# Nodes of a graph network on 128 partitions instead of 125, and transfers of 125 or 127 partitions in two pieces

**Trace summary.** How to read it: one execution, slowest core, us unless ns; L and a number is a source line. 1 busy time by engine, 2 the same in 40 slices (tenths; PEclk the granted TensorE clock), 3 DMA queues, 4 the chain that set the end, 5 groups by cost and what they waited for, 6 DMA issues and landing times.

```text
span 8338.5 us, 58562 instructions
## 1 busy us (share of the span) xinstructions
PE 3058.7 (37%) x15033; PEld 1667.3 (20%) x15033; DVE 5644.0 (68%) x10811; ACT 2268.4 (27%) x6585; POOL 5438.2 (65%) x5372
## 2 busy tenths in 40 slices
PE   3777656666500000100000010000036777667777
PEld 1333333333200000000000000000023443334343
DVE  5666646667577777767787768878875565456554
ACT  0000000000155545335555425555530000000000
POOL 4777767777466666556666646666647666666666
PEclk8777767778655555555555555555557887778787
DMA  2333323333244444444444434444423233223332
GB/s 79 96 98 98 96 78 95 98 94 100 85 139 140 141 140 140 122 127 140 142 142 139 137 105 143 140 139 143 141 60 96 94 98 95 84 91 98 96 95 88
DMA packets 372529, 932.47 MB, mean 112 GB/s; under 512 B 107837, under 2 KB 140807, under 8 KB 372185
## 3 DMA queue, kind: packets, MB, share of 16 engines
q0 software_dynamic: 220208, 517.27, 22.5%
q1 hardware_dynamic: 151977, 411.38, 13.2%
HBM read 521.42 MB, written 406.65 MB: 111 GB/s over the span
## 4 chain that ended last, share of the span: by engine, by line
issue 21%; POOL 20%; another core or an unknown queue 19%; DVE 17%; PE 15%; ACT 3%; DMA 3%; SPq 2%; DVEq 1%; POOLq 0%
POOL arena L1702 20%; PE banks_ps L1431 7%; DVE work L814 4%; PE cin_ps L1431 3%; DVE pair_ps L774 2%; PE cout_ps L1431 2%; DVE pair_ps L771 2%; DVE work L810 1%; DMA arena<-table,near_idx 1%; DVE UA L776 1%; DVE outs L681 1%; PE banks_ps L1384 1%; PE banks_ps L1420 1%; DVE work L697 1%
## 5 line engine op out<-in xcount | busy, mean ns | idle before, releaser
L1702 POOL DMA_INDIRECT arena<-table,near_idx x5002 | 5049.2, 1009 | 2234.4 <-issue 1544.3
L1431 PE MATMUL banks_ps<-arena,work 125*128 125x384 bf16 x6750 | 1429.6, 363 | 484.6 <-issue 408.4
L1408 PE MATMUL cin_ps<-ident,tails 128*128 128x128 f32 x9 | 2.7, 438 | 3708.5 <-DVE tails L938 3708.5
L1181 ACT ACTIVATE arena<-banks_ps,tile_base 125x128 bf16<-125x128 f32 x432 | 158.6, 367 | 3499.7 <-remote 2175.1
L697 DVE TENSOR_TENSOR work<-arena 125x640 bf16<-125x640 bf16 x1890 | 914.1, 484 | 58.5 <-issue 37.0
L1431 PEld LDWEIGHTS banks_ps<-arena,work 125*128 125x128 bf16 x6750 | 697.2, 106 | 1128.6 <-issue 737.2
L814 DVE TENSOR_TENSOR_SCAN work<-banks_ps,work 128x1024 f32<-128x1024 f32 x336 | 769.6, 2290 | 11.5
L771 DVE COPY_PREDICATED pair_ps<-near_late,pair_ps 128x896 f32<-128x896 uint8 x336 | 368.4, 1096 | 574.2 <-remote 285.5
L1408 PEld LDWEIGHTS cin_ps<-ident,tails 128*128 128x128 f32 x9 | 1.5, 212 | 3710.7 <-DVE tails L938 3710.7
L681 DVE SCALAR_TENSOR_TENSOR outs<-outs,same,arena 128x128 f32<-128x128 f32 x1568 | 544.1, 347 | 280.9 <-DMA arena<-table,near_idx 224.0
L681 DVE SCALAR_TENSOR_TENSOR outs<-outs,fence,arena 128x128 f32<-128x128 f32 x1568 | 544.7, 347 | 143.9 <-DMA arena<-table,near_idx 102.6
(11 more groups left out here) (241 smaller groups left out, 5054.8 us busy)
## 6 DMA issues: line engine op xcount, KB each, us to landing
rows_plain<-outs SPq DMA_DIRECT2D x448, 448.0 KB
rows_att<-outs SPq DMA_DIRECT2D x336, 504.0 KB
arena<-table,near_idx POOLq DMA_INDIRECT x5002
table<-arena SPq DMA_DIRECT2D x18, 500.0 KB
qtable<-arena SPq DMA_DIRECT2D x33, 250.0 KB
table<-H SPq DMA_DIRECT2D x24, 250.0 KB
arena<-qtable,near_idx POOLq DMA_INDIRECT x168
arena<-rows_plain,last_i POOLq DMA_INDIRECT x100, 3.3
```

The costliest lines, as they stand in the source:

```text
L1431: ins = pe.matmul(pick_bank[u], hot_src[k][u][:, t, :], parts3[:, :, t, :], start=(t == 0), stop=(t == NB - 1))
L1702: pool.indirect_dma_start(dst, None, tab, bass.IndirectOffsetOnAxis(ap=idx, axis=0))\
```

**Starting point.**

- time, median of 3 runs: 8341.11 us (8340.7 to 8341.98)
- profiled execution: 8340.14 us, its span 8338.5 us
- busy: VectorE, GpSimd, TensorE, ScalarE: 5644.0, 5438.2, 3058.7, 2268.4 us
- edge gathers (128 rows): 5002 instructions, mean 1009 ns
- node gathers (125 rows), plain and attention: 100 of mean 1214 ns, 75 of mean 1237 ns
- hardware queue (loads and stores of SyncE): 151977 packets, 411.38 MB, 13.2% of 16 engines' span
- software queue (GpSimd's gathers): 220208 packets, 517.27 MB, 22.5%
- granted TensorE clock, mean: 0.654 of full speed

**Computes.**

```python
edge_index = jnp.stack([src, dst])
h = relu(layernorm(x)); x = x + sage(h)      # twice: segment_sum(h[src], dst) / degree @ Wl + b + h @ Wr
h = relu(layernorm(x)); x = x + conv(h)      # twice: softmax over edges of q[dst] . k[src], times v[src], summed
h = relu(layernorm(x)); x = x + graph(h)     # once: attention with a bias by edge type, then Wo, norm, gelu MLP, norm
h = relu(layernorm(x)); x = x + gin(h)       # twice: (h + segment_max(h[src], dst)) @ W + b
```

**Patch.** Nodes are laid on all 128 partitions, still 25 per partition, so that 75 slots at the end (three partitions) are empty. The three spare partitions of the node rows are filled with the first 75 nodes; tables in memory have 3200 rows. Input and output still have 3125 rows, so loads and stores of them cover 125 partitions and go as two pieces, 112 and 13 partitions. The loads of 127 partitions go as 112 and 15. The histogram of degrees gets 50 rows of 64 instead of 49.

```diff
--- before.py
+++ after.py
@@ -37,8 +37,11 @@
 HEADS = 8
 CH = D // HEADS
 TYPES = 8
-NP = 125
-NB = N // NP
+NB = 25
+NX = N // NB
+NP = P
+NODES = NP * NB
+EVEN = 112
 GROUP = 7
 RING = 4
 LOOPS = 28
@@ -51,7 +54,7 @@
 FULL = E // STEPS
 REST = E - FULL * STEPS
 LO = 64
-HI = -(-(N + 1) // LO)
+HI = NODES // LO
 AW = D + 2 * HEADS
 PER_BANK = 4
 BLOCKS = [(b, min(b + PER_BANK, NB)) for b in range(0, NB, PER_BANK)]
@@ -146,8 +149,8 @@
             return nc.dram_tensor(name, shape, dt, kind="Internal").ap()
 
 
-        table = {k: dram(f"table{k}", [N, 2 * D if KINDS[k] == ATT else D]) for k in range(PASSES)}
-        qtable = {k: dram(f"qtable{k}", [N, 2 * D]) for k in range(PASSES) if KINDS[k] == ATT}
+        table = {k: dram(f"table{k}", [NODES, 2 * D if KINDS[k] == ATT else D]) for k in range(PASSES)}
+        qtable = {k: dram(f"qtable{k}", [NODES, 2 * D]) for k in range(PASSES) if KINDS[k] == ATT}
         rows = {SUM: dram("rows_plain", [EPAD, D]), ATT: dram("rows_att", [EPAD, AW])}
         rows[MAX] = rows[SUM]
         dst_unsorted = dram("dst_unsorted", [EPAD], I32)
@@ -241,7 +244,7 @@
         kvq = arena[0:NP, NB * AW:NB * AW + QBUF * PER_BANK * 3 * D].rearrange(
             "p (s i f) -> p s i f", s=QBUF, f=3 * D)
         T1 = outs[:, 0:NB * D].rearrange("p (i f) -> p i f", f=D)
-        aT = work[:, 0:N]
+        aT = work[:, 0:NODES]
         T2 = work[:, NB * D:2 * NB * D].rearrange("p (i f) -> p i f", f=D)
         KN = KEEP[:, :].rearrange("p (i f) -> p i f", f=D)
 
@@ -322,6 +325,7 @@
 
 
         s_x = [sem(f"x_loaded{b}") for b in range(NBLK)]
+        s_spare = sem("spare_rows_filled")
         s_edges = sem("edges_loaded")
         s_weights = sem("weights_loaded")
         s_parts = sem("bias_parts_laid")
@@ -456,7 +460,7 @@
             return 16 * NBLK * sum(KINDS[j] != ATT for j in range(k + 1))
 
         def kvq_stores(b):
-            return 3 + (b in (0, NBLK - 1))
+            return 3 + 2 * (b == 0) + (b == NBLK - 1)
 
         def kvq_count(k, b):
             mine = range(b % QBUF, NBLK, QBUF)
@@ -599,15 +603,17 @@
             step(v.memset(before[:, :], -1), "pads")
             for stage, b in in_stages("start"):
                 if stage == 0:
-                    v.wait_ge(s_x[b], 16)
+                    if b == 0:
+                        v.wait_ge(s_spare, 16)
+                    v.wait_ge(s_x[b], 32)
                     moments("h0", XR, b)
                     rectified(XR, H, b)
                 elif stage == 1:
                     inverse_root("h0", b)
             v.wait_ge(s_const, 5)
 
-            v.wait_ge(s_edges, 16 * 6)
-            v.wait_ge(s_before, 16)
+            v.wait_ge(s_edges, 16 * 9)
+            v.wait_ge(s_before, 32)
             step(v.tensor_copy(dstf, dst_i[:, :]))
             step(v.tensor_copy(small[:, 0:1], before[:, :]))
             step(v.tensor_tensor(equal[:, 0:1], dstf[:, 0:1], small[:, 0:1], ALU.is_lt))
@@ -1575,17 +1581,21 @@
             def block_of(a, b):
                 return by_part(a)[:, BLOCKS[b][0]:BLOCKS[b][1], :]
 
+            sp.dma_start(XR[NX:NP, :, :], by_part(A["x"])[0:NP - NX, :, :]).then_inc(s_spare, 16)
             for b, (b0, b1) in enumerate(BLOCKS):
-                sp.dma_start(XR[0:NP, b0:b1, :], block_of(A["x"], b)).then_inc(s_x[b], 16)
+                for p0, p1 in ((0, EVEN), (EVEN, NX)):
+                    sp.dma_start(XR[p0:p1, b0:b1, :], block_of(A["x"], b)[p0:p1, :, :]).then_inc(s_x[b], 16)
             sp.wait_ge(s_vec, MARK["pads"])
             for dst, name in ((src_i, "src"), (dst_i, "dst"), (type_i, "edge_type_8")):
-                sp.dma_start(dst[0:FULL, :], A[name][0:FULL * STEPS].rearrange("(p t) -> p t", t=STEPS))\
-                    .then_inc(s_edges, 16)
+                by_row = A[name][0:FULL * STEPS].rearrange("(p t) -> p t", t=STEPS)
+                for p0, p1 in ((0, EVEN), (EVEN, FULL)):
+                    sp.dma_start(dst[p0:p1, :], by_row[p0:p1, :]).then_inc(s_edges, 16)
                 sp.dma_start(dst[FULL:FULL + 1, 0:REST], A[name][FULL * STEPS:E].rearrange("(p t) -> p t", p=1))\
                     .then_inc(s_edges, 16)
-            sp.dma_start(before[1:FULL + 1, :],
-                         A["dst"][0:FULL * STEPS].rearrange("(p t) -> p t", t=STEPS)[:, STEPS - 1:STEPS],
-                         allow_slow_non_contiguous=True).then_inc(s_before, 16)
+            row_ends = A["dst"][0:FULL * STEPS].rearrange("(p t) -> p t", t=STEPS)[:, STEPS - 1:STEPS]
+            for p0, p1 in ((0, EVEN), (EVEN, FULL)):
+                sp.dma_start(before[1 + p0:1 + p1, :], row_ends[p0:p1, :],
+                             allow_slow_non_contiguous=True).then_inc(s_before, 16)
             for b, (b0, b1) in enumerate(BLOCKS):
                 sp.wait_ge(s_norm, NORM["h0", b])
                 sp.dma_start(block_of(table[0], b), H[0:NP, b0:b1, :]).then_inc(s_table, 16)
@@ -1633,7 +1643,8 @@
 
                     if b == 0:
                         sp.dma_start(after[:, 0:b1 - 1, :], queries[:, 1:b1, :]).then_inc(done, 16)
-                        sp.dma_start(after[0:NP - 1, NB - 1, :], queries[1:NP, 0, :]).then_inc(done, 16)
+                        for p0, p1 in ((0, EVEN), (EVEN, NP - 1)):
+                            sp.dma_start(after[p0:p1, NB - 1, :], queries[1 + p0:1 + p1, 0, :]).then_inc(done, 16)
                     else:
                         sp.dma_start(after[:, b0 - 1:b1 - 1, :], queries).then_inc(done, 16)
                     if b == NBLK - 1:
@@ -1656,7 +1667,7 @@
                 sp.dma_start(node_info[i].rearrange("(h l) -> h l", l=LO), a[:, :]).then_inc(s_info, 16)
             sp.wait_ge(s_info, 32)
             for i in range(2):
-                sp.dma_start(info[0:NP, i, :], node_info[i, 0:N].rearrange("(p i) -> p i", i=NB))\
+                sp.dma_start(info[0:NP, i, :], node_info[i, 0:NODES].rearrange("(p i) -> p i", i=NB))\
                     .then_inc(s_infold, 16)
             store_linear(1, "lin0")
             store_rows(1)
@@ -1678,8 +1689,9 @@
             store_rows(6)
             for b, (b0, b1) in enumerate(BLOCKS):
                 sp.wait_ge(s_vec, MARK[f"result_{b}"])
-                sp.dma_start(block_of(A["out"], b), XR[0:NP, b0:b1, :]).then_inc(s_out, 16)
-            sp.wait_ge(s_out, 16 * NBLK)
+                for p0, p1 in ((0, EVEN), (EVEN, NX)):
+                    sp.dma_start(block_of(A["out"], b)[p0:p1, :, :], XR[p0:p1, b0:b1, :]).then_inc(s_out, 16)
+            sp.wait_ge(s_out, 32 * NBLK)
 
 
         @block.gpsimd
```

**Estimate beforehand.** Transfers were taken to bind the attention seams, TensorE the four others, and edge loads the start. The terms 39 + 26 + 33 + 20 + 39 = 157 us gave 8184 us, range 8145 to 8220.

**Outcome.** New time over old: 0.9878, so faster.

The changed kernel takes 8242.15 us (median of 6 runs, 8235.58 to 8254.47) where the kernel before takes 8342.45 us on the same chip. The ratio is 0.9878, 95% interval 0.9865 to 0.9891: 100 us or 1.2% faster. The forecast was 8184 us in a range of 8145 to 8220, 158 us faster.

The account below looks back on a forecast made before the run.

Parts of the forecast that it names:

- The step that failed: Node gathers in the seams between edge passes: cheaper on 128 partitions, 6 us over 25 of them in the second attention seam.
- the second attention seam: Node-table stores ahead of the second attention pass: sixteen DMA engines instead of about five keep up with projections, about 39 us.
- the four seams outside attention: Seams between passes bound by TensorE: cheaper node gathers give about 5 us each, 20 in all.
- narrow stores bound the seams inside the attention layers: Node-table stores inside attention layers: transfers bind, with about five of sixteen DMA engines busy, at 98 GB/s.
- The sizes of those three seams: Seams ahead of the three attention passes: 26, 39 and 33 us saved, in that order.
- the projection taken at 3549.95: Second attention seam: read as the last projection, with GpSimd's first gather of the next pass starting at 3587.30.
- The start: Kernel start: edge loads in even pieces land about when the first norm ends, removing VectorE's wait, 39 us.
- The rival that I named: Seams: stores on all engines hold up gathers, 128-row matmuls lower TensorE's clock a little; about 8365 us, chance slower 0.02.
- The passes: Seven edge passes: on 128 partitions before and after, same gathers, scans and picks; no term in the sum.

**Why the prediction was right and wrong.**

Main cause of the gain: loads, stores and tables no longer go over 125 or 127 partitions. Main cause that it is 100 us and not 157: the node gathers, now on 128 partitions, come every 1.25 us and not every 1.5, and at that pace TensorE's increments reach ScalarE late, by up to 12.6 us, in six of the seven seams. With a 0.2 us pause after each of them, and nothing else, the changed kernel went from 8301.17 to 8250.73 us on one chip, from a ratio of 0.9887 to the kernel before to one of 0.9819.

- **The step that failed** is that cheaper node gathers shorten the seams. The prediction took 6 us for it in the second attention seam, and said of the four seams outside attention that TensorE binds them, "where cheaper gathers give about 5 us each, 20 in all". Those four grew by 9.0, 6.5, 1.6 and 1.6 us, 18.7 together, a miss of 39 us. The gathers were cheaper as foretold, 0.94 us against 1.18. But that is what did the harm. With the gathers back on 125 partitions and 1.5 us apart, all else as changed, the same seams took 50.8, 103.1, 50.3 and 50.9 us, 3 to 8 us less each than the seams of the kernel before on the same chip (58.4, 109.5, 53.5 and 55.1), 21.5 in all. So the predicted 20 us were there, but not from cheap gathers, since the gathers were as dear as before. Part of it comes with the wide stores: with late increments present, table stores on 125 partitions instead of 128 made these four seams 7 us longer. Where the rest comes from no run shows.
- **That narrow stores bound the seams inside the attention layers was right.** Before, the next pass began 37.8 us after an eviction near the end of the second of these seams; after, 7.4 us. With the table stores alone put back on 125 partitions the changed kernel took 0.9976 of the kernel before instead of 0.9887, some 75 us. The DMA share in the storing part was 0.32 before and 0.51 to 0.55 after. The Trainium skill (DMA: Bandwidth & Descriptors, section "Why a DMA increments its semaphore by 16 and not by 1") has a transfer take the largest number of engines up to 16 that divides the slowest dimension of both its sides, so 5 for 125, 16 for 112 or 128, and 1 for 127. The 0.32 of the stores agrees with five of sixteen. So do the edge loads on 127 partitions with one of sixteen: in the trace of before, 0.06 of the engines are busy from 21 to 60 us at 25 GB/s.
- **The sizes of those three seams were too large.** The prediction said 26, 39 and 33 us, 98 in all; they gave 11.1, 26.0 and 26.3, 63 in all. The wait from the last projection to the next pass fell by 21.7, 27.8 and 24.4 us, 74 in all. The part ahead of it, which cheaper gathers were to shorten, changed by +10.6, +1.7 and -1.8 us. With the pause after each gather, and so without late increments, the three seams were 24.6, 31.2 and 22.8 us shorter than those of the kernel before on the other experiment chip, 79 in all. So of the 35 us that are missing here some 20 are the sum's own, and the late increments account for the rest (on one chip the pause alone shortened these three seams by 24 us). In the second seam one error was of reading: the projection taken at 3549.95 is the last but one; the last was taken at 3554.35, after VectorE had waited 3.65 us for a store, which leaves 33 us of waiting and not 37.
- **The start was right in kind and undersized.** The prediction took 39 us for the wait for the edge arrays. In the profile the first edge gather is 49.3 us earlier. Splitting the edge loads alone, in the kernel before, moved it from 80.4 to 36.2 us and gave 46.5 us in the time. I had looked only at VectorE's idle time and not at the table stores queued behind those loads, from which the first gather reads: SyncE had issued the last of them at 69.8 us before and at 26.2 after. Most of the last 5 us come with the loads of node rows in even pieces (31.8 us with the table stores alone back on 125 partitions).
- **The rival that I named did not come about.** It had stores on all engines hold up the gathers, and 128-row matmuls lower TensorE's clock. The node gathers kept their 1.25 us while the stores ran, and the mean granted clock was 0.654 before and 0.657 after. With the wide stores and matmuls kept and only the gathers narrowed, the time was 0.9823 of before. What held up the other engines were the gathers. I had no rival in which making a transfer cheaper slows down engines that do not use it.
- **The passes** changed by +5.5 us in 7647 us in the profiled pair, pass by pass between -3.5 and +8.2. No part of the sum stood on them.

Without the late increments the forecast would very likely have been met: the kernel with the pause was 146 us faster than the one before on its chip, and 0.9819 of 8342.45 is 8191 us (an estimate). By parts that is 49 us at the start and 567.6 - 467.4 = 100 in the seams. But luck has a share in that, since a start taken 10 us too short and attention seams taken 20 us too long partly cancel. The late increments cost 50 us in the time and 55 in the seams.

What stays open: why the increments are late. The runs show that it needs the pace and not the width of the gathers, nor wide stores. It looks like a backlog that grows while gathers come at 1.25 us and drains when they end: in the changed kernel's second attention seam the gathers began at 3444.5, TensorE's increments came late from about 3467 on, and the late wait ended 3.5 us after the last gather. A count of the completions of the node gathers that each trace holds points the same way, 16 being due for each of the 175 gathers:

```
kernel                              completions recorded, share of those due
before                              0.97
node gathers 125, stores 128        0.94
node gathers 128, with the pause    0.83
changed                             0.38
node gathers 128, stores 125        0.37
```

Where increments are late, records of them are missing too. Whether the way of the increments themselves is full, or that of the records, and whether the delay would exist with nothing recorded, no run here can tell, since each of them was recorded.

**What to carry to other kernels.**

Look at the partition count of every load and store before anything else: stores on 125 ran at 98 GB/s and loads on 127 at 25 GB/s, where stretches with 128 or 112 and the rest ran at 154 to 167 GB/s without being bound by it, and a DMA share of 0.32 or 0.06 that stays flat while an engine waits is its mark. But when a burst of GpSimd gathers becomes faster, look at the handshakes of the other engines during the burst: if one takes a finished result more than a few us late and its releaser is given as remote, put the gathers a little further apart and measure. The gathers may have a lower best pace than the one at which they can be issued. Edge gathers on 128 partitions follow each other 1.25 us apart too, all through the passes of both kernels; what a pause would do there no run has tried.

**What the runs showed of the hardware that I had not expected.**

- A gather on 128 partitions is cheaper to issue than the same on 125: mean 964 ns against 1214 (plain rows), 978 against 1237 (attention rows).
- Gathers 1.25 us apart, each of 16 completions, made TensorE's increments up to 14 us late for ScalarE (12.6 us in the result's run, 14.0 on an experiment's chip); 1.44 us apart they did not. The DMA share in such a seam was only 0.46 with the waits and 0.52 without.
- An added 0.22 us operation and its wait, 175 times on the engine that issues the gathers, made the kernel 50 us faster.
- The matmuls on 128 rows cost what those on 125 did: the large group of picks has a mean of 363 ns in both.
- The seven passes of one and the same kernel took some 40 us longer on another chip (7652.7 and 7691.6 us in the changed kernel), while its seams took 518.4 and 522.9.
